# A quantised projection with a residual: activation-stationary against weight-stationary tiles, and who makes the low parts

**Profiler page.** The page is one execution under the profiler, slowest core; times in us unless marked ns, Lnnn a source line. Parts: engine busy times, 40 slices in busy tenths (PEclk is TensorE's granted clock), DMA queues, the critical chain, the costliest instruction groups (busy, mean ns, idle before and its releaser), DMA issues.

```text
span 246.3 us, 2731 instructions
## 1 busy us (share of the span) xinstructions
PE 207.3 (84%) x824; PEld 156.6 (64%) x824; DVE 146.4 (59%) x220; ACT 106.4 (43%) x125; POOL 128.2 (52%) x98
## 2 busy tenths in 40 slices
PE   0485232699989897799899999999999999999994
PEld 0332010376747574487688888888888888888883
DVE  3969999999899999999963421213222121213111
ACT  2529979885979799969320110101010110101000
POOL 6308999999899999998512303123030312303000
PEclk9999999999999999999999999999999999999999
DMA  5999997323332332430006524224142413111111
GB/s 124 214 241 220 201 244 168 85 85 87 89 85 85 87 86 85 170 88 0 0 25 229 181 79 128 79 92 126 44 128 79 133 60 110 44 43 43 54 74 43
DMA packets 40537, 26.10 MB, mean 106 GB/s; under 512 B 19792, under 2 KB 36176, under 8 KB 40528
## 3 DMA queue, kind: packets, MB, share of 16 engines
q1 hardware_dynamic: 35920, 21.80, 34.1%
q10 hardware_dynamic: 4608, 4.20, 5.9%
HBM read 13.41 MB, written 8.39 MB: 88 GB/s over the span
## 4 chain that ended last, share of the span: by engine, by line
PE 57%; POOL 26%; issue 6%; DVE 4%; ACT 4%; DMA 1%; SPq 0%; POOLq 0%; ACTq 0%
PE acc L353 18%; PE acc L354 18%; PE acc L355 18%; POOL quant L201 6%; POOL quant L199 6%; POOL wl L214 5%; POOL xl L780 4%; POOL quant L208 3%; POOL norm L776 2%; ACT masks L462 2%; PE acc L320 1%; DMA cb<-in_condB_codebook_dram 1%; PE acc L319 1%; DVE delta L575 1%; DVE loraBlo L617 1%
## 5 line engine op out<-in xcount | busy, mean ns | idle before, releaser
L353 PE MATMUL acc<-wh,xh 128*128 128x512 f32 x256 | 102.8, 402 | 6.3 <-POOL wl L214 3.6
L354 PE MATMUL acc<-wl,xh 128*128 128x512 f32 x256 | 100.7, 393 | 0.0
L355 PE MATMUL acc<-wh,xl 128*128 128x512 f32 x256 | 100.6, 393 | 0.0
L678 DVE COPY_PREDICATED quant<-masks,acc 128x512 f32<-128x512 int32 x112 | 72.5, 741 | 2.0 <-ACT masks L462 1.6
L780 POOL TENSOR_TENSOR xl<-xT,xh 128x1024 fp32r<-128x1024 f32 x12 | 29.7, 2471 | 81.2 <-ACT xh L446 81.2
L720 DVE COPY out_sb<-acc 128x512 f32<-128x512 f32 (+1 forms) x26 | 18.0, 691 | 88.9 <-PE acc L355 84.4
L462 ACT ACTIVATE masks<-norm,nthr 128x1024 f32<-128x1024 f32 x56 | 62.2, 1148 | 3.0 <-POOL norm L776 1.6
L353 PEld LDWEIGHTS acc<-wh,xh 128*128 128x128 f32 x256 | 48.7, 190 | 22.0 <-POOL wl L214 5.4
L355 PEld LDWEIGHTS acc<-wh,xl 128*128 128x128 f32 x256 | 48.7, 190 | 10.3
L354 PEld LDWEIGHTS acc<-wl,xh 128*128 128x128 f32 x256 | 48.8, 191 | 9.6
L446 ACT CAST xh<-xT 128x1024 fp32r<-128x1024 f32 x12 | 12.6, 1049 | 89.1 <-DVE xT L634 86.3
(11 more groups left out here) (67 smaller groups left out, 96.6 us busy)
## 6 DMA issues: line engine op xcount, KB each, us to landing
out_dram<-out_sb SPq DMA_DIRECT2D x30, 256.0 KB, 2.0
wraw<-in_L_cond_weight_dram SPq DMA_DIRECT2D x32, 128.0 KB, 3.2
quant<-lowest SPq DMA_DIRECT2D x8, 512.0 KB, 3.7
xraw<-in_x_dram ACTq DMA_DIRECT2D x32, 128.0 KB, 2.7
xraw<-in_x_dram SPq DMA_DIRECT2D x24, 128.0 KB, 4.2
masks<-in_x_dram SPq DMA_DIRECT2D x8, 128.0 KB, 4.7
norm<-in_L_cond_lora_A_dram SPq DMA_DIRECT2D x2, 256.0 KB, 4.7
out_dram<-xT SPq DMA_DIRECT2D x2, 256.0 KB, 2.0
```

Of the source, the lines that this page charges most:

```text
L353: nc.tensor.matmul(acc[:, bank, :], hi, wh[:, q, :], start=first, stop=False)
L354: nc.tensor.matmul(acc[:, bank, :], hi, wl[:, q, :], start=False, stop=False)
L355: return nc.tensor.matmul(acc[:, bank, :], lo, wh[:, q, :], start=False, stop=last)
L678: nc.vector.copy_predicated(quant[:, p % CODES, c, :], masks[:, (TH * p + k) % MASKS, c, :].bitcast(I32), acc[:, BANK_C, k + 1:k + 2].to_b ...
```

**Old kernel.**

| what | before |
|---|---|
| measured, median of 3 | 247.88 us (247.58 to 248.15) |
| the profiled execution, its own time | 248.39 us |
| its span in the trace | 246.3 us |
| TensorE busy | 207.3 us (84%), 824 matmuls |
| VectorE busy | 146.4 us (59%) |
| ScalarE busy | 106.4 us (43%) |
| GpSimd busy | 128.2 us (52%) |
| granted TensorE clock | 1.000 |
| HBM read, written | 13.41 MB, 8.39 MB |
| stores `out_dram<-out_sb`, median to landing | 2.0 us |

**Task.**

```python
lora_delta = lora_B @ lora_A * (LORA_ALPHA / LORA_RANK)      # 32 / 64
cb = codebook / jnp.clip(jnp.max(jnp.abs(codebook)), 1e-08)
scale = jnp.exp(scale_log)
wg = (weight + lora_delta).reshape(O, I // GROUP, GROUP)     # GROUP = 128
normalized = wg / scale
thresholds = (cb[:-1] + cb[1:]) * 0.5
idx = jnp.searchsorted(thresholds, normalized, side='left')
quantized = cb[idx]
w = jax.lax.stop_gradient(quantized - normalized) + normalized
w_q = (w * scale).reshape(O, I)
w_eff = w_q + lora_delta
return x + x @ w_eff.T
```

**Modification.** All sixteen activation tiles are transposed and split once and stay in SBUF. The weight is worked in eight tiles of 128 outputs by 1024 inputs, in their natural layout, with the output rows on the partitions, and each is the stationary operand against 512 tokens. The scale is then one value for a partition and a group, so a table of codes times scale is kept in PSUM and the pick takes the scaled code itself; the buffer of picked codes starts from the lowest scaled code, written by GpSimd. TensorE transposes the finished weight tile through an identity (eight transposes for a tile). Results come with outputs on the partitions; VectorE transposes them in blocks of 32 on their way to SBUF, and two output tiles are stored together in pieces of 256 bytes. The low parts of odd activation tiles are made on VectorE and those of even ones on GpSimd. In the diff `XC = 4`, `PAIR = 2`, `NC = 4`, `NX = 16`, `KH = 4`, `TH = 7`.

```diff
+    ot = out.rearrange("a b o -> (a b) o").rearrange("(c t b) (q m e) -> c m q b t e", c=NC, b=Q, q=NA, e=PAIR * Q)
...
+        xh = sb("xh", [P, KT, NX * P], F32R)
+        xl = sb("xl", [P, KT, NX * P], F32R)
+        wh = sb("wh", [P, 2, KT, P], F32R)
+        wl = sb("wl", [P, 2, KT, P], F32R)
...
+        codes = acc[:, BANK_C, :].rearrange("p (c j a h) -> p c j a h", c=C, j=NJ, h=2)
...
+        def x_lo(eng, n):
+            eng.wait_ge(s_xh, n + 1)
+            s = slice(P * n, P * (n + 1))
+            eng.tensor_tensor(xl[:, :, s], xT(n).rearrange("p (k t) -> p k t", k=KT),
+                              xh[:, :, s].bitcast(F32), ALU.subtract).then_inc(s_xl[n % 2], 1)
...
+        def xT(n):
+            return osb[:, 2 + n % 2, :, :].rearrange("p t e -> p (t e)")
...
+            def store(j, c):
+                sp.wait_ge(s_evac, NC * j + c + 1)
+                for q in range(NA):
+                    sp.dma_start(ot[c, j // PAIR, q], osb[Q * q:Q * (q + 1), c, :, :]).then_inc(s_out[c], 16)
...
+            def turn_weight(j, h):
+                pe.wait_ge(s_sum, 2 * j + h + 1)
+                if h == j // KH:
+                    pe.wait_ge(s_diag, j + 1)
+                if 2 * j + h >= 1:
+                    pe.wait_ge(s_wl, 2 * j + h)
+                for k in range(KH):
+                    last = nc.tensor.transpose(acc[:, BANK_W, P * k:P * (k + 1)], v[:, j % 2, P * (KH * h + k):P * (KH * h + k + 1)], ident[:, :])
+                last.then_inc(s_wT, 1)
+            def cell_half(j, c, h):
+                n = NC * j + c
+                if h == 0 and n >= 2:
+                    pe.wait_ge(s_evac, n - 1)
+                if h == 0 and j == 0:
+                    for e in range(2):
+                        pe.wait_ge(s_xl[e], XC // 2 * (c + 1))
+                if c == 0:
+                    pe.wait_ge(s_wl, 2 * j + h + 1)
+                for k in range(KH * h, KH * (h + 1)):
+                    toks = slice(N * c, N * (c + 1))
+                    nc.tensor.matmul(acc[:, n % 2, :], wh[:, j % 2, k, :], xh[:, k, toks], start=k == 0, stop=False)
+                    nc.tensor.matmul(acc[:, n % 2, :], wh[:, j % 2, k, :], xl[:, k, toks], start=False, stop=False)
+                    last = nc.tensor.matmul(acc[:, n % 2, :], wl[:, j % 2, k, :], xh[:, k, toks], start=False,
+                                            stop=k == KT - 1)
+                if h == 1:
+            pe.wait_ge(s_al, 1)
+            pe.wait_ge(s_bl, 2)
+            low_rank(0)
+            low_rank(1)
+            turn_weight(0, 0)
+            for j in range(NJ):
+                for c in range(NC):
+                    if c == NC - 1 and j + 1 < NJ:
+                        turn_weight(j + 1, 0)
+                    cell_half(j, c, 0)
+                    if j == 0 and c == 0:
+                        turn_weight(0, 1)
+                    if c == NC - 1 and j + 1 < NJ:
+                        turn_weight(j + 1, 1)
+                    cell_half(j, c, 1)
+                    if c == 0 and j + 2 < NJ:
+                        low_rank(j + 2)
+                        low_rank(j + 2)
...
+            def x_step(n):
+                if n % 2 == 0 and n >= 1:
+                    x_lo(nc.vector, n - 1)
+                x_turn(n)
+            def add_low_rank(j, h):
+                if h == 0:
+                    dve.wait_ge(s_w[j % 2], 16 * NA * (j // 2 + 1))
+                dve.wait_ge(s_delta, 2 * j + h + 1)
+                u = half(un[:, j % 2, :], h)
+                nc.vector.tensor_tensor(u, u, four(acc[:, BANK_D + 2 * (j % 2) + h, :]), ALU.add).then_inc(s_u, 1)
...
+                nc.vector.copy_predicated(v_half(j, h), m.bitcast(I32),
+                                          codes[:, k + 1, j, :, h].unsqueeze(2).unsqueeze(3)
+                                          .to_broadcast([P, NA, KH, Q])).then_inc(s_pick, 1)
+            def finish(j, h):
+                dve.wait_ge(s_pick, picks_before(j, TH - 1, h))
+                w = v_half(j, h)
+                nc.vector.tensor_tensor(w, w, turned(acc[:, BANK_D + 2 * (j % 2) + h, :]), ALU.add
+                                        ).then_inc(s_sum, 1)
+                if h == j // KH:
+                    dve.wait_ge(s_sum, 2 * j + h + 1)
+                    d = v[:, j % 2, P * j:P * (j + 1)]
+                    nc.vector.tensor_tensor(d, d, ident[:, :], ALU.add).then_inc(s_diag, 1)
+            def w_lo(j, h):
+                dve.wait_ge(s_wh, 2 * j + h + 1)
+                ks = slice(KH * h, KH * (h + 1))
+                nc.vector.tensor_tensor(wl[:, j % 2, ks, :], acc[:, BANK_W, :].rearrange("p (k o) -> p k o", k=KH),
+                                        wh[:, j % 2, ks, :].bitcast(F32), ALU.subtract).then_inc(s_wl, 1)
+            def evacuate(j, c):
+                n = NC * j + c
+                dve.wait_ge(s_main, n + 1)
+                if j == 0 and c == 2:
+                    for e in range(2):
+                        dve.wait_ge(s_xl[e], NX // 2)
+                if j >= PAIR and j % PAIR == 0:
+                    dve.wait_ge(s_out[c], 16 * NA * (j // PAIR))
+                e = j % PAIR
+                nc.vector.transpose(osb[:, c, :, Q * e:Q * (e + 1)],
+                                    acc[:, n % 2, :].rearrange("p (t b) -> p t b", b=Q)).then_inc(s_evac, 1)
...
+            x_step(0)
+            add_low_rank(0, 0)
+            dve.wait_ge(s_u, 1)
+            u = half(un[:, 0, :], 0)
+            r = rscale[:, 0, :].rearrange("p (a h) -> p a h", h=2)[:, :, 0].unsqueeze(2).to_broadcast([P, NA, P])
+            nc.vector.tensor_tensor(u, u, r, ALU.mult).then_inc(s_n0, 1)
+            add_low_rank(0, 1)
+            x_step(1)
+            dve.wait_ge(s_codes, 1)
+            X_AT = {(0, 1): 2, (0, 3): 3, (1, 3): 4, (1, 5): 5}
+            for h in range(2):
+                for k in range(TH):
+                    pick(0, k, h)
+                    if (h, k) in X_AT:
+                        x_step(X_AT[(h, k)])
+                    if (h, k) == (1, 1):
+                        add_low_rank(1, 0)
+                        add_low_rank(1, 1)
+                        w_lo(0, 0)
+                finish(0, h)
+            x_step(6)
+            w_lo(0, 1)
+            x_step(7)
+            for k in range(TH):
+                for h in range(2):
+                    pick(1, k, h)
+                x_step(8 + k)
+                if k == 3:
+                    evacuate(0, 0)
+                if k == 5:
+                    evacuate(0, 1)
+            for h in range(2):
+                finish(1, h)
+            x_step(NX - 1)
+            x_lo(nc.vector, NX - 1)
+            evacuate(0, 2)
+            for j in range(1, NJ):
+                if j + 1 < NJ:
+                    for h in range(2):
+                        add_low_rank(j + 1, h)
+                for h in range(2):
+                    w_lo(j, h)
+                evacuate(j - 1, NC - 1)
+                if j + 1 < NJ:
+                    for k in range(TH):
+                        for h in range(2):
+                            pick(j + 1, k, h)
+                        if k in (2, 5):
+                            evacuate(j, 0 if k == 2 else 1)
+                    for h in range(2):
+                        finish(j + 1, h)
+                    evacuate(j, 2)
                 else:
+                    for c in range(NC):
+                        evacuate(j, c)
...
+            def begin(j):
+                if j >= 2:
+                    pool.wait_ge(s_wT, 2 * (j - 1))
+                nc.gpsimd.tensor_copy(v[:, j % 2, :].rearrange("p (k a d) -> p k a d", k=KT, a=NA),
+                                      scaled0[:, j, :, :].unsqueeze(3).to_broadcast([P, KT, NA, Q])
+                                      ).then_inc(s_init, 1)
+            def normalise(j):
+                pool.wait_ge(s_u, 2 * (j + 1))
+                u = un[:, j % 2, :].rearrange("p (g d) -> p g d", g=G)
+                nc.gpsimd.tensor_tensor(u, u, rscale[:, j, :].unsqueeze(2).to_broadcast([P, G, P]), ALU.mult
+                                        ).then_inc(s_n, 1)
+            pool.wait_ge(s_s0, 2)
+            begin(0)
+            begin(1)
+            x_lo(nc.gpsimd, 0)
+            pool.wait_ge(s_u, 2)
+            u = half(un[:, 0, :], 1)
+            r = rscale[:, 0, :].rearrange("p (a h) -> p a h", h=2)[:, :, 1].unsqueeze(2).to_broadcast([P, NA, P])
+            nc.gpsimd.tensor_tensor(u, u, r, ALU.mult).then_inc(s_n, 1)
+            for n in range(2, 6, 2):
+                x_lo(nc.gpsimd, n)
+            for n in range(6, NX, 2):
+                x_lo(nc.gpsimd, n)
+            for j in range(2, NJ):
+                begin(j)
+                normalise(j)
```

More of the change, by code:

```diff
@@ L50, in cond_residual_kernel @@
     KT = I // P
[L51 to L56, removed]
-    NJ = O // P
-    JB = 4
[L59 to L80, removed]
+    NJ = O // P
+    XC = 4
+    NC = NX // XC
+    N = XC * P
+    TB = N // Q
```

(285 more changed lines are left out.)

354 lines of the change are left out of this document (78 added, 276 removed).

**After the run.** The kernel now needs 11.6% more time.

The kernel after takes 276.67 us (275.44 to 277.09), the one before 247.73 us beside it: a ratio of 1.116, interval 1.1117 to 1.1204. It is slower by 29 us, against 8 forecast. The span of its profiled execution is 275.3 us.

A forecast was written before the change was run, and what follows sets the result against it. VectorE was to bound until the weights are ready, then TensorE: first tile ends near 85, plus 151 for seven tiles, plus 13, gives 249; stores to 254, launch to 256 us, range 247 to 265.

The forecast's parts named there:

- The direction: Whole kernel: the change makes it slower, chance 0.87; faster 0.10, the same 0.03.
- First product near 38 us: First main product: starts near 38 us instead of 47.8, a gain of 10, with 7 picks before it instead of 14.
- The step that failed: First output tile: VectorE finishes transposes and subtractions, woven between 28 picks, near 77 us; the tile ends near 85.
- about 1.5 forecast: First output tile, VectorE: the subtraction for every second activation tile costs about 1.5 us.
- Seven tiles in 164 us: After the first output tile: seven tiles of 96 products take 151 us; transposes and low-rank products add 13 in all.
- The tail of 5 us from the last product to the end: Kernel's end: last product at 249 us, last stores in 256-byte pieces, end near 254.
- forecast landing of 3.2 us: Last stores: 256-byte pieces land like the weight loads, in 3.2 us instead of 2.0.

**Why the prediction was wrong.**

The direction was right and so were most sizes; one step failed, and two terms came out right in part by luck.

- **First product near 38 us: the number held, the reason only in part.** It started at 37.96 us, against 47.76 before. The prediction had 7 picks ahead of it. In fact 11 picks stood there: the first half of the weight tile was ready near 35.3 us, and the product then waited for the low part of activation tile 3, which VectorE made after four picks of the second half. With all low parts on GpSimd it started at 34.15 us. That 38 came out is partly luck.
- **The step that failed: VectorE's passes, counted one after the other, end the activation work near 77 us and the first output tile near 85.** The last low part was ready at 94.8 us and the tile ended at 103.4. The sizes were right (picks in pairs 1.3 us, a transposition 1.23, a low part 1.28 against about 1.5 forecast). What the prediction left out is that VectorE and ScalarE waited for each other in a ring. ScalarE's program had the cast of each activation tile ahead of the next mask; the cast needs VectorE's transposition, which stood behind the picks of the mask before. So transposition, cast, mask and picks ran in single file, 4.6 us a step and 5.8 with a low part on VectorE, where VectorE alone needs 2.5 and 3.6.
- **Shown by order alone.** With each mask of the second weight tile put before the cast, and no work changed, the kernel took 262.7 us instead of 276.7, and the time for which picks waited fell from 18.3 to 4.4 us. With the casts of activation tiles 4, 5 and 6 also moved behind the masks and the weight's high part that VectorE waited for, it took 259.0, and picks waited 1.3 us. There the last low part was ready at 77.0 us and the tile ended at 85.5, close to the forecast: the passes had been summed well, and what was missing were the waits. Casts placed ahead of what VectorE waited for are thus 17.7 us of the 20.7 us by which the forecast of 256 missed. They are also 17.7 of the 29 us that the change cost, and so its main cause.
- **The sharing of the low parts.** On VectorE the odd ones stood inside the ring. With all of them on GpSimd, which was otherwise 16% busy, and the ring left in place, the kernel took 269.5 us: 7.2 less. Its steps were then all 4.6 to 4.65 us. These 7.2 us and the 17.7 cannot simply be added; the two together were not run.
- **Seven tiles in 164 us, TensorE without a pause: 2.7 us too low.** They took 166.7, and TensorE was busy for all of it. Of the difference 1.5 us are the products, 0.227 us apart and not 0.224, and 1.2 us the transpositions and low-rank products between them (14.2 us against 13).
- **The tail of 5 us from the last product to the end: right in size**, 5.2 against 3.3 before, but not by the forecast landing of 3.2 us. Stores landed in 2.5 us (median; 2.0 before). The last results leave in four stores whose issues take 1.97 us together, where the last store before took one issue of 0.33.
- **What stays slower once the ring is gone.** At 259.0 us the kernel is still 11.5 above the one before. By the traces it starts its products 10.6 us sooner, spends 26.6 us of the first tile beyond its 96 products, 14.2 beyond them in the other seven (weight transpositions, low-rank products, the distance between cells) and 1.8 more at the end, against 21.0 of such losses before: 11.0 of span. That the 26.6 us are the price of having all sixteen activation tiles prepared before the first output tile can end is read from these traces; no run took that need away. VectorE's picks are not what is left to gain: with the second weight tile's picks cut to a quarter of their elements (three quarters of its codes are left out) and 6 us less of them, the kernel fell only to 257.9 us. Waits for the refilling of the two activation buffers (6.6 us for two tiles, with the DMA engines 0.87 busy, against 6.2 of VectorE's full passes) and for casts took part of it back. Whether the number of buffers or the transfers bind there was not tested.

**What to carry to other kernels.**

Summing the passes of the busiest engine gives a time only if the other engines' programs let it run. Write down, for each engine, what stands directly ahead of the operation that the next engine waits for. If following these arrows leads back to the start, the time of a step is the sum around the ring, however idle each engine is. An operation whose inputs are ready should not stand behind one that waits for a partner, if the partner needs it. The sign is a pair of engines that name each other as releasers within the same stretch, while no engine is busy all the time. Here the busiest was at 61%; picks waited 17.5 us for masks, casts 35.6 us for transpositions. A wait in one direction is not enough: the kernel before has casts that wait 86.3 us for transpositions, but picks that wait only 2.0 us: no ring. Nor is a total over the page: masks waited 23.7 us for picks in the kernel after, all of it in the seven later output tiles, and 23.6 us with the ring gone. So ask for the waits of the stretch, and follow what stands ahead of the late operation in its own queue.

**What was not expected of the hardware.**

TensorE's clock. After the pause of 14.4 us in the kernel after, products started 0.43 us apart and later 0.23. The timeline of TensorE there:

```profile
77.88 0.77 PE L243 MATMUL acc<-xh,wh 128*128 128x512 f32 x1 [14.44 <-DVE xl L124]
78.44 0.63 PE L244 MATMUL acc<-xl,wh 128*128 128x512 f32 x1
78.87 0.63 PE L245 MATMUL acc<-xh,wl 128*128 128x512 f32 x1
...
83.22 0.40 PE L244 MATMUL acc<-xl,wh 128*128 128x512 f32 x1
83.45 0.40 PE L245 MATMUL acc<-xh,wl 128*128 128x512 f32 x1
```

And its windows, with the columns PE, PEld, DVE, ACT and POOL busy (x), clock, DMA share, GB/s:

```profile
37.90:41.80 3.90, 3.84 (x9) 3.09 (x10) 2.06 (x3) 2.29 (x3) 1.62 (x1) 1.00 0.35 105
...
77.90:82.70 4.80, 4.80 (x11) 3.79 (x12) 2.64 (x4) 2.10 (x2) 2.39 (x1) 0.50 0.37 111
82.70:86.00 3.30, 3.21 (x14) 2.29 (x12) 1.73 (x3) 2.10 (x2) 0.00 (x0) 0.99 0.34 102
```

The granted clock is 0.50 of full (1.2 GHz) and then 0.99 (2.4 GHz). Four such restarts, at 38, 51, 78 and 95 us, ran 9 to 11 products each 0.43 us apart. Only the last stands on the path: from 94.98 to 99.81 us are 11 steps, which at 0.227 would be 2.5 us, so it cost 2.3 us. The Trainium skill says that the array's clock is passed at half or full rate by how busy TensorE has lately been (TensorE: Matmul & The Clock Gate, Part 1: The HAM clock gate), and the trace agrees, but for one thing: at 37.90 the record of the clock still reads 1.00 while the products stand 0.43 us apart. The kernel before shows the same: from 47.8 to 53.4 us its first products stand 0.43 us apart, and its granted clock reads 1.00 there and in the mean of the run. At the first products of these kernels their distance is to be trusted, not the clock's line.
